# Embedding two batches ahead of attention and the other six inside its first step

## The edit

Batches 0 and 1 are embedded alone, with their patches as the stationary operand, so that their result comes out in rows (batch 1 at partition 64); VectorE adds the bias and writes them into `h`, and normalizes the two. The other six are embedded in two halves of 128 output columns: one after the near product, the other inside step 0, between the first gate projection and the forget gates. Their transposes follow the gate product of step 0, and ScalarE keeps one pair ahead of the forget exponentials and two pairs behind them. Text of the two batches is loaded ahead of the constants, that of the six behind them; the text gets a row of zeros in place of a memset. The expert weights' first loads wait for both halves.

```diff
+            def embed_near():
+                for part in range(2):
+                    pe.wait_ge(sem["emb_in"][part], 16 * (2 + part))
+                    for k in range(part * KP // 2, (part + 1) * KP // 2):
+                        x = mm(ps[0:PAIR, C, 0:D], xnear[:, k, :], tokw[:, k, :], k == 0, k == KP - 1)
+                x.then_inc(sem["near_ps"], 1)
+
+            def embed_rest(c):
+                for part in range(2):
+                    pe.wait_ge(sem["rest_in"][part], 16 * (2 - part))
+                    for k in range(part * KP // 2, (part + 1) * KP // 2):
+                        x = mm(ps[:, c, 0:REST], tokw[:, k, c * P:(c + 1) * P], xpat[:, k, :], k == 0, k == KP - 1)
                 x.then_inc(sem["embT_ps"], 1)
...
                 if front:
                     project_fg(i)
+                if i == 0:
+                    embed_rest(1)
...
                 if front:
                     gate(i)
+                if i == 0:
+                    turn_embeddings(0)
+                    turn_embeddings(1)
+                    turn_embeddings(2)
...
-            embed_all()
-            pe.wait_ge(sem["const_in"], 16)
-            pe.wait_ge(sem["embT"], 1)
-            turn_embeddings()
-            for i in range(B + 3):
+            embed_near()
+            embed_rest(0)
+            step(0)
+            for i in range(1, B + 3):
                 step(i)
...
-            act.wait_ge(sem["const_in"], 16)
-            act.wait_ge(sem["emb_in"][1], 16 * 3)
-            embedding_bias()
-            act.wait_ge(sem["zero_set"], 1)
+            rstd1(0)
+            keep_xnT(0)
+            embedding_bias(0)
+            keep_fgT(0)
+            rstd1(1)
+            embedding_bias(1)
             keep_images(0)
-            keep_images(1)
-            rstd1(0)
-            keep_images(2)
-            keep_images(3)
-            act.wait_ge(sem["pads_set"], 1)
-            for i in range(B + 3):
+            step(0)
+            for i in range(1, B + 3):
                 step(i)
...
                 if front:
                     forget(i)
+                if i == 0:
+                    keep_images(1)
+                    keep_images(2)
+                if front:
                     gate_exp(i)
...
+            def add_bias(b):
+                if b == 0:
+                    dve.wait_ge(sem["near_ps"], 1)
+                    dve.wait_ge(sem["emb_in"][1], 16 * 3)
+                tt(h[0:IMG, b, 0, :], ps[64 * b:64 * b + IMG, C, 0:D], biasr[:, :], ALU.add, sem["img01"])
+
+            def first_layernorm(b):
+                dve.wait_ge(sem["rstd1"], b + 1)
+                wait_count(dve, sem["xnT_ps"], b)
+                for t in range(2):
+                    x = nc.vector.tensor_scalar(xn[:, t, :], h[:, b, t, :], mv1[:, t, 0:1], rs1[:, t:t + 1],
+                                                ALU.subtract, ALU.mult)
+                x.then_inc(sem["xn"], 1)
...
             dve.wait_ge(sem["acc2"], 1)
+            add_bias(0)
+            add_bias(1)
             hidden_stats(0)
-            dve.wait_ge(sem["pads_set"], 1)
+            first_layernorm(0)
             hidden_stats(1)
+            first_layernorm(1)
             step(0)
...
-                if i + 1 < B:
+                if 1 < i + 1 < B:
                     layernorm1(i + 1)
...
-            sp.dma_start(cst[:, :], consts).then_inc(sem["const_in"], 16)
+            text = txt.rearrange("b t d -> t b d")
+            for n in range(2):
+                of = slice(2 * n, B if n else 2)
+                done = sem["text_in" if n else "near_text"]
+                sp.dma_start(h[IMG:R, of, 0, :], text[0:R - IMG, of]).then_inc(done, 16)
+                sp.dma_start(h[0:R, of, 1, :], text[R - IMG:TXT + 1, of]).then_inc(done, 16)
+                if n == 0:
+                    sp.dma_start(cst[:, :], consts).then_inc(sem["const_in"], 16)
+            sp.dma_start(wfg[:, :, :], wfg1).then_inc(sem["wts_front"], 16)
             sp.wait_ge(sem["zero_set"], 1)
-            text = txt.rearrange("b t d -> t b d")
-            sp.dma_start(h[IMG:R, :, 0, :], text[0:R - IMG]).then_inc(sem["text_in"], 16)
-            sp.dma_start(h[0:N - R, :, 1, :], text[R - IMG:TXT]).then_inc(sem["text_in"], 16)
-            sp.dma_start(wfg[:, :, :], wfg1).then_inc(sem["wts_front"], 16)
-            sp.wait_ge(sem["zero_set"], 2)
             sp.dma_start(wf2s[0:DK, :], wf2).then_inc(sem["wts_front"], 16)
...
-            sp.wait_ge(sem["embT_ps"], 1)
+            sp.wait_ge(sem["embT_ps"], KD)
```

More of the change, by code:

```diff
@@ L15 @@
 IMG = 49
+PAIR = 64 + IMG
+REST = (B - 2) * IMG
 TXT = 128
@@ L55 @@
 B0, B1, B2, B3, F0, F1, F2, C = range(8)
-PAIRED = "emb_in table_io h1_stored".split()
+PAIRED = "emb_in rest_in table_io h1_stored".split()
 RINGS = {"rows_in": E, "out_rows": YB, "w1_in": WB, "w2_in": WB}
-SEMS = """const_in wts_front wts_proj wts_back text_in table_clear zero_set pads_set embT_ps embT emb_ps img_kept wo_scaled
+SEMS = """near_ps img01 near_text const_in wts_front wts_proj wts_back text_in table_clear zero_set pads_set embT_ps embT emb_ps img_kept wo_scaled
  stats1 mv1 ln1 rstd1 xn xnT_ps xnT fg_ps fgT f_ps f_exp f_ln f_sig s G Dx ek eDx ST S_ps S
@@ L65, with program @@
  go_dispatch go_scatter xe_rows xeT_ps xeT hid_ps hid ye_ps yeT yb_ps yout idx""".split()
-def program(nc, patches, txt, tok_w, tok_b, wq, wk, wv, wfg1, wf2, wg2, wo, norm_w, wr, w1, w2, consts, out):
+def program(nc, near, patches, txt, tok_w, tok_b, bias_row, wq, wk, wv, wfg1, wf2, wg2, wo, norm_w, wr, w1, w2, consts, out):
     with ExitStack() as ctx:
@@ L91, in program @@
         wrs = sb("wrs", [P, KD, E])
-        embT = sb("embT", [P, KD, B * IMG])
+        embT = sb("embT", [P, KD, REST]); biasr = sb("biasr", [IMG, D])
         w1s = sb("w1s", [P, WB, KD, F]); w2s = sb("w2s", [P, WB, KF, D])
         tokw = w1s[:, :, :, :].rearrange("p a k f -> p (a k f)")[:, 0:KP * D].rearrange("p (k d) -> p k d", k=KP)
-        xpat = w2s[:, :, :, :].rearrange("p a k f -> p (a k f)")[:, 0:KP * B * IMG].rearrange(
-            "p (k t) -> p k t", k=KP)
+        w2flat = w2s[:, :, :, :].rearrange("p a k f -> p (a k f)")
+        xpat = w2flat[:, 0:KP * REST].rearrange("p (k t) -> p k t", k=KP)
+        xnear = w2flat[:, KP * REST:KP * (REST + PAIR)].rearrange("p (k t) -> p k t", k=KP)
         h = sb("h", [R, B, 2, D])
@@ L211, in mm, with turn_embeddings @@
                 return nc.tensor.matmul(o, lhsT, rhs, start=start, stop=stop)
-            def embed_all():
+            def embed_near():
                 for part in range(2):
                     pe.wait_ge(sem["emb_in"][part], 16 * (2 + part))
-                    for c, k in ((c, k) for c in range(KD) for k in range(part * KP // 2, (part + 1) * KP // 2)):
-                        x = mm(ps[:, c, 0:B * IMG], tokw[:, k, c * P:(c + 1) * P], xpat[:, k, :],
-                               k == 0, k == KP - 1)
-                x.then_inc(sem["embT_ps"], 1)
-            def turn_embeddings():
-                for b in range(B):
-                    bank, at = [B2, B3, C, F2][b // 2], (b % 2) * D
+                    for k in range(part * KP // 2, (part + 1) * KP // 2):
[6 more added lines that the diff above has]
+                        x = mm(ps[:, c, 0:REST], tokw[:, k, c * P:(c + 1) * P], xpat[:, k, :], k == 0, k == KP - 1)
+                x.then_inc(sem["embT_ps"], 1)
+            def turn_embeddings(n):
+                pe.wait_ge(sem["embT"], KD)
+                if n == 2:
+                    pe.wait_ge(sem["img01"], 2)
+                for b in (2 * n, 2 * n + 1):
                     for c in range(KD):
-                        x = nc.tensor.transpose(ps[0:IMG, bank, at + c * P:at + (c + 1) * P],
+                        x = nc.tensor.transpose(ps[0:IMG, [B0, B1, C][n], b % 2 * D + c * P:b % 2 * D + (c + 1) * P],
                                                 embT[:, c, b * IMG:(b + 1) * IMG], ident)
-                    if b % 2:
-                        x.then_inc(sem["emb_ps"], 1)
+                x.then_inc(sem["emb_ps"], 1)
             def turn(o, src, done):
@@ L238, in turn_xn @@
                 pe.wait_ge(sem["xn"], b + 1)
+                if b == 0:
+                    pe.wait_ge(sem["const_in"], 16)
                 wait_count(pe, sem["S"], b)
@@ L251, in forget_gates @@
                 pe.wait_ge(sem["fgT"], b + 1)
-                if b == 0:
-                    pe.wait_ge(sem["img_kept"], B // 2)
                 for hp in range(HP):
@@ L294, in qk_products @@
                     pe.wait_ge(sem["qkT"], b + 1)
+                    pe.wait_ge(sem["img_kept"], 3)
                     wait_count(pe, sem["a1"], b)
@@ L325, in turn_u, with turn_QE @@
                 x.then_inc(sem["u_ps"], 1)
-            def turn_QE(b, front):
+            def turn_QE(b):
                 pe.wait_ge(sem["pexp"], b + 1)
-                if front:
+                if b + 1 < B:
                     pe.wait_ge(sem["v"], b + 2)
@@ L447, in step @@
```

(57 more changed lines are left out.)

## What the kernel has to compute

```python
h = patches(x) @ W.T + b                      # 8 x 49 x 256, over 768 inputs
h = concatenate([h, txt], axis=1)             # 8 x 177 x 256
n = layernorm(h)
q, k, v = silu(n @ Wq), silu(n @ Wk), n @ Wv  # 8 heads of 32
f = n @ Wf1 @ Wf2                             # 8 heads of 64 slots
log_f = log_sigmoid(f); s = 1 - exp(log_f)
# hk: decayed by exp(log_f), plus k s;  p = softmax(q hk)
# hv: decayed by exp(log_f), plus s v;  o = p hv
o = o * sigmoid(n @ Wg1 @ Wg2)
h = h + rmsnorm_per_head(o) * norm_w @ Wo
h = h + experts(layernorm(h))                 # top 1 of 8, capacity 177
```

## Baseline

| what | value |
|---|---|
| measured time | 360.49 us |
| the profiled execution | 362.52 us, its span 360.7 us |
| TensorE busy | 295.2 us, 82% |
| VectorE, ScalarE, GpSimd busy | 49%, 42%, 36% |
| TensorE on the chain that ended last | 65% |
| TensorE busy 24 to 33 us, 33 to 41, 41 to 45 | 7.91, 1.13, 3.94 us |
| granted clock in these three | 0.81, 0.89, 0.50 |
| TensorE busy 95 to 120 us, granted clock | 24.45 us, 1.00 |

### Its profile

The page is one execution under the profiler, slowest core; times in us unless marked ns, Lnnn a source line. Parts: engine busy times, 40 slices in busy tenths (PEclk is TensorE's granted clock), DMA queues, the critical chain, the costliest instruction groups (busy, mean ns, idle before and its releaser), DMA issues.

```text
span 360.7 us, 6820 instructions
## 1 busy us (share of the span) xinstructions
PE 295.2 (82%) x2840; PEld 259.5 (72%) x2840; DVE 175.0 (49%) x391; ACT 152.9 (42%) x279; POOL 128.8 (36%) x104
## 2 busy tenths in 40 slices
PE   3847487999999999999999975773039999999991
PEld 2437367888887888888888864542039999999991
DVE  4121337468888888888878856643020110111100
ACT  1146345357668575675765732312002332222220
POOL 6024415154157556475571544050400111222212
PEclk9998679699999999999999988965559999999997
DMA  7999100000100101001010010101063656761000
GB/s 274 265 373 409 69 0 3 2 1 2 22 2 19 28 0 31 15 14 31 3 28 16 9 37 4 36 9 39 14 179 118 218 186 222 252 206 67 19 14 29
DMA packets 17117, 29.41 MB, mean 82 GB/s; under 512 B 7366, under 2 KB 13114, under 8 KB 15038
## 3 DMA queue, kind: packets, MB, share of 16 engines
q1 hardware_dynamic: 9613, 24.85, 21.0%
q0 software_dynamic: 7040, 2.92, 3.7%
q10 hardware_dynamic: 432, 1.21, 0.9%
HBM read 23.00 MB, written 5.98 MB: 80 GB/s over the span
## 4 chain that ended last, share of the span: by engine, by line
PE 65%; DVE 14%; issue 6%; ACT 5%; DMA 4%; POOL 3%; POOLq 0%; DVEq 0%; ACTq 0%; SPq 0%
PE ps L211 56%; DVE uT L717 5%; PE ps L324 2%; ACT xf L631 2%; DMA table<-rows,slot 2%; DVE PAs L788 2%; PE ps L335 2%; DVE st L809 1%; DMA w1s<-in_tok_w 1%; PE ps L288 1%; PE ps L233 1%; DVE rows L717 1%; ACT S L535 1%; PE ps L508 1%; POOL xn L967 1%
## 5 line engine op out<-in xcount | busy, mean ns | idle before, releaser
L1048 POOL DMA_INDIRECT out<-eDx,ix x16 | 15.4, 963 | 85.0 <-DVE ix L937 70.9
L944 DVE SCALAR_TENSOR_TENSOR eDx<-ps,PAs 96x256 f32<-96x256 f32 (+1 forms) x16 | 7.0, 474 | 75.7 <-PE ps L508 75.7
L1012 POOL DMA_INDIRECT table<-rows,slot x16 | 33.4, 2085 | 27.9 <-issue 27.9
L211 PE MATMUL ps<-gab,w1s 128*128 128x177 f32 x256 | 41.4, 321 | 0.6 <-ACT gab L535 0.6
L211 PEld LDWEIGHTS ps<-gab,w1s 128*128 128x128 f32 x256 | 40.3, 196 | 0.9 <-issue 0.9
L211 PE MATMUL ps<-ST,w2s 128*128 128x177 f32 x256 | 40.2, 314 | 0.0
L211 PEld LDWEIGHTS ps<-ST,w2s 128*128 128x128 f32 x256 | 38.6, 190 | 0.0
L211 PEld LDWEIGHTS ps<-QET,ST 64*89 64x89 f32 (+1 forms) x640 | 25.6, 156 | 7.4 <-DVE QET L717 3.8
L211 PE MATMUL ps<-QET,ST 64*66 64x66 f32 (+2 forms) x640 | 27.6, 239 | 3.6 <-DVE PAs L788 2.2
L717 DVE TENSOR_TENSOR PAs<-ps,maskP 89x1068 f32<-89x1068 f32 x16 | 20.3, 1266 | 17.4 <-PE ps L211 17.1
L967 POOL TENSOR_SCALAR xn<-h,mv,rs 89x256 f32<-89x256 f32 x16 | 21.2, 1326 | 15.4 <-ACT rs L535 15.4
(11 more groups left out here) (126 smaller groups left out, 610.9 us busy)
## 6 DMA issues: line engine op xcount, KB each, us to landing
w1s<-in_w SPq DMA_DIRECT2D x8, 1024.0 KB, 5.3
w2s<-in_w SPq DMA_DIRECT2D x8, 1024.0 KB, 5.5
table<-zero SPq DMA_DIRECT2D x1, 1560.0 KB, 13.3
PAs<-table SPq DMA_DIRECT2D x8, 195.0 KB, 4.3
w2s<-in_patches ACTq DMA_DIRECT2D x2, 588.0 KB, 5.9
w1s<-in_tok_w SPq DMA_DIRECT2D x2, 384.0 KB, 5.8
out<-rows SPq DMA_DIRECT2D x8, 89.0 KB
h<-in_txt SPq DMA_DIRECT2D x1, 704.0 KB
```

What stands on the lines that cost most here:

```text
L211: return nc.tensor.matmul(o, lhsT, rhs, start=start, stop=stop)
L1012: nc.gpsimd.indirect_dma_start(out=table, out_offset=bass.IndirectOffsetOnAxis(ap=slot[:, par, t:t + 1], axis=0), in_=rows[:, par, t, :], ...
L1048: nc.gpsimd.indirect_dma_start(out=out_rows, out_offset=bass.IndirectOffsetOnAxis(ap=ix[0:n, e, t:t + 1], axis=0), in_=yo[0:n, e % YB, t, ...
```

## Measured

New time over old: 1.0584, so slower.

The changed kernel took 385.65 us against 361.35 us for the kernel before (medians of four runs each). The ratio of the comparison is 1.0584, 95% interval 1.0518 to 1.0651: the change is slower by 5.8%. That ratio is taken over the runs in the fast state only, so it is not the quotient of the two medians, which would be 1.067.

A forecast was written before the change was run, and what follows sets the result against it. One serial chain was taken to bound the kernel up to the first attention product, TensorE from there. 5.9 us at the first exponential plus 0.5 in the tail gave 6.4 us, so 354.1 us, range 350.8 to 357.5.

The forecast's parts named there:

- the weights of the first gate projection (the front weights) are queued behind the text again and land at about 16 us: Before the first gate projection: its weights, again issued behind the text, land 12.1 us after issue, about 16 us.
- Embedding two batches alone brings the first norm forward by 9 us, its transposes from 24 to 15: At the first norm: near product until 10 us, first half until about 14, norm about 0.8; transposes near 15, not 24.
- Of the 9 us, 5.9 stay at the first exponential of the forget gates: At the forget gates: weights, second half and one image pair come first; first exponential at 23.5 us instead of 29.40.
- The tail from there to the slot transposes (the products that start attention) shortens by 0.5 us: After the first exponential: GpSimd loses a 2.41 us norm, two image copies (1.1 us) delay ScalarE; about 0.5 us shorter.
- What the slot transposes gain counts at full value at the end: From the slot transposes at 40.98 us TensorE paces the kernel, so an earlier start there counts in full.
- The way to a slower kernel that was named, TensorE at its slow pace through the embedding and the gates, about 364 us: Slow TensorE through embedding and gates, exponential no earlier than 29.40, image copies and slow first attention step added; slower 0.04.

## Afterwards

### Why the prediction was wrong

**The main cause.** The change loads the second tile of text as 89 rows (one zero row more) instead of 88, and such a transfer moves at 24 GB/s with a DMA share of 0.07, about one engine of sixteen, while the issues behind it on the same queue stand still. With these transfers alone cut into 88 rows and one, the changed kernel took 360.91 us against 364.09 for the kernel before on the same chip, 1.2% faster by the comparison's ratio (0.5 to 1.9), where the change as made is 5.8% slower. With the 89 rows alone put into the kernel before, that took 386.13 us. Cut into 86 rows and three instead, the text moves at twice the rate and share (48 GB/s, 0.14) and the changed kernel takes 371.95 us. With the 89-row text of the six batches only issued last, behind the weights, TensorE's first gate projection starts at 24.53 us instead of 43.02 and the kernel takes 373.02 us.

The Trainium skill states the rule, on the page "DMA: Bandwidth & Descriptors" in the section "Why a DMA increments its semaphore by 16 and not by 1": a transfer is spread over the largest number of engines, at most 16, that divides its slowest dimension on both sides. By it 89, a prime, gives one engine and 86 two; the shares of 0.07 and 0.14 agree. By it 88 rows would go to 11 engines, which no row here shows.

**The step that failed: the weights of the first gate projection (the front weights) are queued behind the text again and land at about 16 us.** Their landing was taken over from the kernel before (12.1 us from issue to landing) although the text ahead of them had another shape. Measured, the first load took 25.0 us, the second, which the projection waits for too, landed at 42.9, and the projection started at 43.02 us. The prediction spoke of the queue's order and not of its pace; the row count in the diff (`R` in place of `N - R`) was passed over.

**Embedding two batches alone brings the first norm forward by 9 us, its transposes from 24 to 15: the mechanism was right.** With the text cut at 88 rows the first transposes of the norm start at 16.07 us instead of 24.07, so 8 us of the 9 are there. The product of the two batches was done at 9.8 us (10 expected), the first half of the rest at 14.6 (14 expected), and VectorE's norm took 0.73 us for an estimated 0.8.

**Of the 9 us, 5.9 stay at the first exponential of the forget gates: right in kind, too large.** Even with the text cut at 88 rows the gate projection starts at 18.43 us (16 expected), once the second of its two loads has landed; the 12.1 us were the landing of the first. The second half of the embedding takes 4.42 us ahead of the forget gates (3 to 4 expected): the granted clock was 0.72 from 18 to 24 us, between its two levels of 1.2 and 2.4 GHz, after 1.00 from 12 to 18, when TensorE was busy for 2.36 us of 6. The first exponential comes at 26.70 us, not 23.5. That is 2.7 us ahead of the kernel before, for an expected 5.9.

**The tail from there to the slot transposes (the products that start attention) shortens by 0.5 us: it shortened by 1.5.** From the first exponential to the slot transposes it was 40.98 - 29.40 = 11.58 us before and 36.79 - 26.70 = 10.09 us with the text cut at 88 rows. Together, 2.7 + 1.5 = 4.2 us at the transposes, for an expected 6.4.

**What the slot transposes gain counts at full value at the end: true of the loss, not shown of the gain.** In the changed kernel the transposes are 20.2 us late and the span is 20.4 us longer. With the text cut at 88 rows they are 4.2 us early, but the profiled span is 359.9 us against 360.7, only 0.8 us shorter. Up to 230 us 3.7 us of the gain are left. Then the chain of the kernel before, and below it that of the 88-row kernel, shows the same 22 records of TensorE:

```profile
234.58 2.75 PE ps L211 x22
```

```profile
230.88 4.89 PE ps L218 x22
```

They took 2.1 us longer at a lower granted clock (0.50, the lower level, from 230.3 to 236 us, against 0.89 from 234 to 238 us before), and at about 267 us 32 records took 7.32 us instead of 6.55. Why the clock fell earlier there stays open: in the 4 us ahead of the fall TensorE was as busy in both (about 73%, at 1.00). By the runs' times the gain lies between 3.2 us (the medians) and 4.3 us (1.2% of 364.09), so how much of the 4.2 us usually arrives is not settled.

**The way to a slower kernel that was named, TensorE at its slow pace through the embedding and the gates, about 364 us: not the way it happened.** In the changed kernel the products of the two batches and of the first half were done at 12.4 us. TensorE then waited for data.

### What to carry to other kernels

When a diff changes the row count of a transfer, count the rows before pricing anything behind it: here one row more on 88 cost 22 us in the kernel before (386.13 against 364.09) and about 25 us in the changed one (385.65 against 360.91, of two comparisons), and two transfers, 88 rows and one, bring it back. In these profiles the sign is a DMA share near one sixteenth at a steady 24 GB/s, together with an issue on the same queue that takes about as long as the transfer ahead of it. Moving such a transfer to the end of the queue frees the others but not whoever needs its data: with the text issued last, VectorE still waited 11.09 us for it.

### What was not expected of the hardware

- A text transfer of 1 KB rows moved at 24 GB/s with 89 rows and at 48 with 86; the same text in 88 rows went by within stretches of 251 to 296 GB/s (6 to 18 us of that kernel, all transfers together).
- An issue on the SP queue stood for 23.18 us, and for 31.21 us in the kernel before with 89 rows. The waiting is charged to an issue behind the slow transfer, which may itself be small (three rows, 12.30 us).
- The 534 KB of text issued last landed 32 us after issue, where 24 GB/s alone would give 23. Expert weights had been issued meanwhile; whether they, or the loads ahead of it in the queue, made the difference stays open.
